# Pairwise interactions of 40 embeddings: 49 instead of 50 quads a chunk, look-ups in blocks of four units, an even step plan

## The edit

A chunk has 49 quads instead of 50. Each pair of groups now has 6 mixed tiles (`WINS`, pairs 1 to 4; pair 0 keeps its 3), so that the two mixed quads of a pair need only 7 of their 8 corners; the four corners that are free in pairs 1 to 4 take the four fields of group 3 against group 0, and that quad is gone. The tiles are filled by 13 or 14 copies instead of 6 (`runs_of`), 60 a chunk instead of 30. The first mixed quad of a pair stands four quads after the odd group's first one instead of two: group 5 is first used at quad 11 and mixed at 15, group 7 at 23 and 27, group 9 at 39 and 43, group 3 at 4 and 8. Twos start anew in each chunk, so each chunk opens with a cycle of one quad. Look-ups of chunks 2 and 3 are 3 groups each, and in chunks 1 and 2 they come as two units a quad (six parts), 4 units a two, in 6 twos a chunk. Layer 1's steps come in batches of 3, 2, 2. Counted: chunks 1 and 2 have 1 cycle of one quad with 3 steps, 16 twos with steps, 6 twos with look-ups and 2 twos with neither; chunk 3 has one of the last kind. Each gather has its own mark. Units have 7 slots, and `MADE_AHEAD` has them made 8 to 1 quads ahead, the even ones by ACT; the ring of POOL's DMAs (`dynamic_dma_scratch_size`) is set to 4096 bytes; `zs` has 12 tiles instead of 14, `eT` 3 more slots.

```diff
+WINS = {1: {0: (1, 2, 3, 4), 2: (1, 3, 4, 5), 3: (1, 4, 5, 6), 4: (1, 5, 6, 7), 5: (0, 1, 6, 7), 6: (0, 1, 2, 7), 7: (0, 1, 2, 3)},
...
+def pair_quads(p):
...
+    blocks = [(mover % Q, c + mover // Q, ("mix", p, WIN_TILES[p].index(fields)) if mover < 2 * Q - 1 else ("group", c))
+              for mover, fields in WINS[p].items()]
+    loser = next(mover for mover in range(Q) if mover not in WINS[p])
+    return [[blocks[-1]] + blocks[Q - 1:-1], [(loser, 3, ("group", 0))] + blocks[:Q - 1]]
...
-        of_g = [[(r, g, ("group", other)) for r in range(Q)] for other in range(c)]
-        quads += of_c + of_g[:2] + both + of_g[2:]
+        of_g = [[(r, g, ("group", other)) for r in range(Q)] for other in range(c) if (g, other) != (3, 0)]
+        early = 1 if p == 1 else Q
+        quads += of_c[:Q - 1] + (pair_quads(1) if p == 2 else []) + of_c[Q - 1:] + of_g[:early]
+        quads += (pair_quads(p) if p != 1 else []) + of_g[early:]
...
-HOT_COUNT = (4, 4, 4, 2)
+HOT_COUNT = (4, 4, 3, 3)
...
-HOT_SLOTS = 4
+HOT_SLOTS, FIRST_UNITS = 7, 4
...
-            starts = list(range(0, len(tile) - 1, 2)) if t > 1 else [0, 4] if at < 2 else [0]
+            starts = [0] + list(range(len(tile) % 2 + 2, len(tile) - 1, 2))
...
-CYCLES = [(0,)] + [(at, at + 1) for at in range(1, TOTAL - 1, 2)] + [(TOTAL - 1,)]
+CYCLES = []
+for t in range(CHUNKS):
+    CYCLES += [(t * QUADS,)] + [(t * QUADS + n, t * QUADS + n + 1) for n in range(1, QUADS, 2)]
...
-                blocks += [(hots[batch[-1][3]], u) for u in range(0, UNITS, 2)]
+                blocks += [(hots[batch[-1][3]], u) for u in range(0, UNITS, FIRST_UNITS)]
...
-                sides[at].append(("hot", h, u))
-                sides[at + 1].append(("hot", h, u + 1))
+                for unit in range(u, u + FIRST_UNITS):
+                    sides[at + (unit - u) // 2].append(("hot", h, unit))
...
-UNITS_FROM = 7
+UNITS_FROM = 6
...
-    return [g > 1 and u == 5, ((h - HOT_COUNT[0]) * UNITS + u) % 3 > 0, u % 2 == 1][min(t, 2)]
+    return [g > 1 and u == 5, ((h - HOT_COUNT[0]) * UNITS + u) % 3 > 0, u % 2 == 0][min(t, 2)]
...
-MADE_AHEAD = 4
+MADE_AHEAD = (8, 5, 7, 4, 6, 3, 5, 1)
...
-PARTS_AT = [0, 6, 11]
+PARTS_AT = list(range(GATHERS))
...
-        eT = sb("eT", [PART, ET_SLOTS + len(MIXES), CHUNK])
+        eT = sb("eT", [PART, ET_SLOTS + MIX_SLOTS, CHUNK])
...
-        zs = sb("zs", [PART, 2, KT, CHUNK])
+        zs = sb("zs", [PART, Z_SLOTS, CHUNK])
...
+                for k, fields in enumerate(WIN_TILES[p] if p > 0 else []):
+                    for slot, field, count in runs_of(fields):
+                        row = EMB * (field % Q)
+                        sp.dma_start(eT[EMB * slot:EMB * (slot + count), ET_SLOTS + k, :],
+                                     eT[row:row + EMB * count, slot_of(t, 2 * p + field // Q), :]).then_inc(mixed, 16)
...
-                        dve.wait_ge(mixed, 16 * 2 * len(MIXES) * (t * len(MIXED) + mixed_of(n)))
+                        dve.wait_ge(mixed, 16 * (t * sum(COPIES) + sum(COPIES[:mixed_of(n) + 1]) - COPIES[0]))
...
-    nc = bacc.Bacc("TRN2", target_bir_lowering=False, num_devices=1)
+    nc = bacc.Bacc("TRN2", target_bir_lowering=False, num_devices=1, dynamic_dma_scratch_size=4096)
```

More of the change, by code:

```diff
@@ L32, with runs_of @@
 MIXES = ((0, 1, 1, 1), (0, 0, 0, 1), (1, 1, 0, 0))
+WINS = {1: {0: (1, 2, 3, 4), 2: (1, 3, 4, 5), 3: (1, 4, 5, 6), 4: (1, 5, 6, 7), 5: (0, 1, 6, 7), 6: (0, 1, 2, 7), 7: (0, 1, 2, 3)},
[3 rows of a table added]
+WIN_TILES = {p: [fields for mover, fields in wins.items() if mover < 2 * Q - 1] for p, wins in WINS.items()}
+MIX_SLOTS = 2 * Q - 2
+def runs_of(fields):
+    runs = []
+    for slot, field in enumerate(fields):
+        if runs and field == runs[-1][1] + runs[-1][2] and field % Q:
+            runs[-1][2] += 1
+        else:
+            runs.append([slot, field, 1])
+    return runs
+def pair_quads(p):
+    c, g = 2 * p, 2 * p + 1
+    if p == 0:
+        mix = [("mix", p, k) for k in range(len(MIXES))]
+        return [[(0, g, ("group", c)), (1, g, mix[2]), (2, c, mix[1]), (3, c, mix[1])],
+                [(0, c, ("group", g)), (1, c, mix[0]), (3, g, ("group", g)), (2, g, mix[2])]]
+    blocks = [(mover % Q, c + mover // Q, ("mix", p, WIN_TILES[p].index(fields)) if mover < 2 * Q - 1 else ("group", c))
+              for mover, fields in WINS[p].items()]
+    loser = next(mover for mover in range(Q) if mover not in WINS[p])
+    return [[blocks[-1]] + blocks[Q - 1:-1], [(loser, 3, ("group", 0))] + blocks[:Q - 1]]
 def plan_quads():
@@ L40, in plan_quads @@
         c, g = 2 * p, 2 * p + 1
-        mix = [("mix", p, k) for k in range(len(MIXES))]
-        both = [[(0, g, ("group", c)), (1, g, mix[2]), (2, c, mix[1]), (3, c, mix[1])],
-                [(0, c, ("group", g)), (1, c, mix[0]), (3, g, ("group", g)), (2, g, mix[2])]]
         of_c = [[(r, c, ("group", other)) for r in range(Q)] for other in range(c)]
-        of_g = [[(r, g, ("group", other)) for r in range(Q)] for other in range(c)]
-        quads += of_c + of_g[:2] + both + of_g[2:]
+        of_g = [[(r, g, ("group", other)) for r in range(Q)] for other in range(c) if (g, other) != (3, 0)]
+        early = 1 if p == 1 else Q
+        quads += of_c[:Q - 1] + (pair_quads(1) if p == 2 else []) + of_c[Q - 1:] + of_g[:early]
+        quads += (pair_quads(p) if p != 1 else []) + of_g[early:]
     return quads
@@ L53, in fields_of @@
         return [tile[1] * Q + q for q in range(Q)]
+    if tile[1] > 0:
+        return [2 * tile[1] * Q + field for field in WIN_TILES[tile[1]][tile[2]]]
     return [(2 * tile[1] + side) * Q + q for q, side in enumerate(MIXES[tile[2]])]
@@ L84, in last_quad @@
     return [n for n in range(QUADS) if g in groups_of(n)][-1]
+COPIES = [2 * len(MIXES)] + [sum(len(runs_of(fields)) for fields in WIN_TILES[p]) for p in range(1, GROUPS // 2)]
 MIXED = [[n for n in range(QUADS) if mixed_of(n) == p] for p in range(GROUPS // 2)]
@@ L93 @@
 PAIR_BANKS = 3
+Z_SLOTS = 12
 TRANSPOSE_AHEAD = 1
@@ L162, in plan_sides @@
         hots = [h for h, (t_, _) in enumerate(HOTS) if t_ == t + 1]
-        twos = range(t * QUADS + 1, (t + 1) * QUADS, 2)
+        twos = [cycle[0] for cycle in CYCLES if t * QUADS <= cycle[0] < (t + 1) * QUADS]
         blocks = []
@@ L681, in _ @@
             rest(2, 0)
-            for u in range(HOT_SLOTS):
+            for u in range(FIRST_UNITS):
                 make_unit(2, u)
@@ L802, in mlp @@
                     last = pe.matmul(banks[out_tile], [w1s, w2s][layer][:, k, m * PART:(m + 1) * PART],
-                                     [zs[:, t % 2, k, :], h1s[:, k % M1, :]][layer], start=k == 0, stop=end)
+                                     [zs[:, (t * KT + k) % Z_SLOTS, :], h1s[:, k % M1, :]][layer], start=k == 0, stop=end)
                 else:
```

29 lines of the change are left out of this document (16 added, 13 removed), and 3 rows, old and new, of the table WINS.

## The program it belongs to

```python
NUM_FIELDS = 40
_I_IDX, _J_IDX = np.triu_indices(NUM_FIELDS, k=1)
e = jnp.stack([tbl_0[ids[:, 0]], ..., tbl_39[ids[:, 39]]], axis=1)      # 2048 x 40 x 32
z = jnp.einsum('bke,kef,bkf->bk', e[:, _I_IDX, :], W, e[:, _J_IDX, :])  # W: 780 x 32 x 32
h = jnp.concatenate([z, dense_ctx], axis=1)                             # 796 columns
h = jnp.maximum(h @ W_top1 + b_top1, 0.0)                               # 512
h = jnp.maximum(h @ W_top2 + b_top2, 0.0)                               # 256
y = h @ W_top3                                                          # 1
```

## Baseline

| | us |
|---|---|
| median of 3 runs | 658.86 |
| lowest, highest | 657.85, 658.96 |
| span of the profiled execution | 861.5 |
| its PE busy | 747.6 |
| its DVE busy | 540.2 |
| its POOL busy | 402.1 |
| its ACT busy | 241.3 |

### One profiled run, no edit

The page is one execution under the profiler, slowest core; times in us unless marked ns, Lnnn a source line. Parts: engine busy times, 40 slices in busy tenths (PEclk is TensorE's granted clock), DMA queues, the critical chain, the costliest instruction groups (busy, mean ns, idle before and its releaser), DMA issues.

```text
span 861.5 us, 11435 instructions
## 1 busy us (share of the span) xinstructions
PE 747.6 (87%) x4928; PEld 222.9 (26%) x4928; DVE 540.2 (63%) x513; ACT 241.3 (28%) x181; POOL 402.1 (47%) x423
## 2 busy tenths in 40 slices
PE   4768886898889799998899999799988979998998
PEld 1212221222222122222222222222222222222333
DVE  6666665686557566574656658665656665775840
ACT  3524643756123234434302233400000000000002
POOL 6735463454526356446445645454645645453000
PEclk9979997998979889899998889999999989998999
DMA  8712202011201202010111010100110110100100
GB/s 264 254 32 70 70 11 60 17 34 46 72 26 29 69 8 63 18 32 12 46 46 47 11 45 11 45 11 8 48 45 11 48 45 11 46 11 7 37 1 1
DMA packets 26963, 38.08 MB, mean 44 GB/s; under 512 B 9552, under 2 KB 16352, under 8 KB 26784
## 3 DMA queue, kind: packets, MB, share of 16 engines
q1 hardware_dynamic: 13568, 30.49, 10.8%
q0 software_dynamic: 13312, 6.84, 5.3%
q10 hardware_dynamic: 32, 0.01, 0.0%
HBM read 22.36 MB, written 0.01 MB: 26 GB/s over the span
## 4 chain that ended last, share of the span: by engine, by line
PE 63%; another core or an unknown queue 16%; DVE 9%; ACT 7%; issue 3%; DMA 1%; DVEq 0%; SPq 0%; ACTq 0%
PE tps L729 24%; PE zps L751 17%; PE mlp_ps L802 12%; DVE prods L707 8%; PE mlp_ps L782 7%; PE tps L802 3%; ACT hot L561 3%; ACT hot L564 3%; DMA zs<-in_hot_table 1%; ACT zs L530 0%; ACT parts L553 0%; PE zps L738 0%; ACT eT L579 0%; DVE hot L650 0%
## 5 line engine op out<-in xcount | busy, mean ns | idle before, releaser
L707 DVE TENSOR_TENSOR prods<-tps,eT 128x1024 f32<-128x1024 f32 x400 | 469.6, 1218 | 264.6 <-PE tps L729 141.4
L514 POOL DMA_INDIRECT rows<-in_table,idx x416 | 401.5, 965 | 381.7 <-DVE prods L707 257.4
L729 PE MATMUL tps<-eT,weights 32*128 32x512 f32 x1600 | 302.0, 677 | 62.8 <-DVE prods L707 42.3
L751 PE MATMUL zps<-prods,select 128*32 128x512 f32 x1600 | 224.7, 652 | 13.5 <-ACT zs L530 10.6
L729 PEld LDWEIGHTS tps<-eT,weights 32*128 32x128 f32 x1600 | 87.1, 194 | 231.2 <-DVE prods L707 113.7
L782 PE MATMUL mlp_ps<-hot,parts 128*32 128x512 bf16 x1344 | 113.3, 421 | 27.8 <-issue 10.8
L561 ACT ACTIVATE hot<-ids,minus_code 128x2048 bf16<-128x2048 int16 x47 | 93.8, 1995 | 67.3 <-PE mlp_ps L782 46.6
L802 PE MATMUL mlp_ps<-zs,w1s 128*128 128x512 f32 x182 | 94.3, 649 | 6.8 <-ACT eT L579 6.8
L564 ACT ACTIVATE hot<-hot,ones 128x2048 bf16<-128x2048 bf16 x47 | 94.1, 2002 | 1.5
L751 PEld LDWEIGHTS zps<-prods,select 128*32 128x32 f32 x1600 | 38.7, 112 | 178.4 <-issue 112.0
L530 ACT ACTIVATE zs<-zps 128x512 f32<-128x512 f32 x28 | 16.7, 597 | 211.5 <-PE zps L751 123.3
(11 more groups left out here) (29 smaller groups left out, 50.1 us busy)
## 6 DMA issues: line engine op xcount, KB each, us to landing
eT<-eT SPq DMA_DIRECT2D x38, 192.0 KB
ids<-in_hot_ids SPq DMA_DIRECT2D x14, 512.0 KB
rows<-in_table,idx POOLq DMA_INDIRECT x416
eT<-eT SPq DMA_DIRECT2D x38, 128.0 KB
eT<-eT SPq DMA_DIRECT2D x38, 64.0 KB
zs<-in_hot_table SPq DMA_DIRECT2D x4, 512.0 KB, 7.9
w1s<-in_w SPq DMA_DIRECT2D x1, 1792.0 KB
weights<-in_wt SPq DMA_DIRECT2D x1, 960.0 KB
```

What stands on the lines that cost most here:

```text
L514: pool.indirect_dma_start(rows[:, k % ROW_SLOTS, m * EMB:(m + 1) * EMB], None, table, bass.IndirectOffsetOnAxis(ap=idx[:, g, t, m:m + 1], ...
L707: dve.tensor_tensor(prods[:, at % PROD_SLOTS, 2 * half:2 * half + 2, :], tps[:, (2 * at + half) % PAIR_BANKS, :, :], tiles, ALU.mult).then ...
L729: last = pe.matmul(tps[:, (2 * at + half) % PAIR_BANKS, bank, :], weights[part, n, :], eT[part, slot_of(t, g), :], start=True, stop=True)
L751: last = pe.matmul(zps[EMB * r:EMB * (r + 1), :], select[:, off:off + EMB], prods[:, at % PROD_SLOTS, bank, :], start=kt < KT - 1 and slot ...
```

## Forecast, written ahead of the run

PE was taken as the bound in twos with steps, PE and DVE level with look-ups, DVE with a transpose as well. Terms -8.4 + 0.3 + 2.6 - 1.3 - 1.3 + 0.2 = -7.9 from 658.86 gave 651.0 us, range 645.5 to 657.0.

## Timing with the edit

Run time went down by 0.92%.

The changed kernel takes **652.46 us** (median of four runs, 650.84 to 653.26), the kernel before 658.36 us beside it. The ratio is 0.9908, with a 95% interval of 0.9891 to 0.9926. The forecast was 651.0: faster, but by 7.9 us where 5.9 were measured.

A forecast was written before the change was run, and what follows sets the result against it.

The forecast's parts named there:

- Quads, -8.4: All chunks: one quad less a chunk, four in all, each 2.09 us on PE, so -8.4 us.
- three cycles of one quad: Chunks 1 to 3: cycles of a single quad cost 1.07 + 0.88 + 0.19 against 2.09, +0.2 us.
- Chunk 0, -1.3: Two empty twos (quads 5 and 6, 49 and 50) replaced by ones with look-ups: -0.8 and -0.5, so -1.3 us.
- Rival E: Some wait of the new order, a cycle of one quad or an `mlp_ps` drain, takes back the 8 us: 658.5; 4%.
- The head, 0: Before the first product: same instructions but for one small DVE addition to ids, so it stays, 0.
- Copies, 0: Mixed tiles: 14 copies take 8.7 or 11.2 us on SP's queue, just covered by five quads of at least 11.75: 0.
- rival A: Copies of the mixed tiles come late and the kernel is slower: cost 18 us, 669 us in all; 7%.
- B: POOL's gathers fall behind in chunk 0, so DVE stands at groups 7, 8 and 9: +2 to +6, 655 us; 12%.
- D: POOL's smaller DMA ring is full, so gathers wait for earlier ones to land: 790 us or more; 3%.
- Marks, slots, ring, 0: POOL's marks and smaller DMA ring cost 0; seven unit slots gain 0, with up to -5 for the range.
- rival C: DVE's waits for slots and its surplus are on the path in undisturbed executions too: another -3 to -5, 647 us; 14%.
- The missing 8 us: Whole kernel before: the sum gave 651, 1% under the median 658.86; the missing 8 us were taken as unchanged.

The follow-up runs named there:

- the clean trace of before: The kernel before run once more with no edit, for a trace in which no stretch stands still: 658.41 us in a single run.

## Afterwards

### Why the prediction came out as it did

**Quads, -8.4: right.** From quad 49 to the end the kernel needs 487.4 before and 480.6 after. By the measured twos: four quads at 2.09, -8.4; look-up twos 12 x 6.72 + 12 x 4.18 against 24 x 5.43, +0.5 (forecast +0.3); five twos with nothing at 4.58 to 4.65 against 4.18, +2.1 (+2.6); DVE's surplus 0.2 against 2.1, -1.9 (-1.3); three cycles of one quad, +0.9 (+0.2). Sum -6.8, as the trace has it. The forecast of the same terms, with its -1.3 for chunk 0 left out, is -6.6. The mechanism of each term is the one forecast, but that the sum fits to 0.2 is in part luck: the terms are off by +0.2, -0.5, -0.6 and +0.7. What the list leaves out is small and cancels too, +0.6 in the last quads and the tail against -0.7 at the start of chunk 1, where the kernel before lost that much (the last 0.5 of the forecast's -1.3 lay there). The most mis-sized term is the cycle of one quad: a transform and a reduce that stand alone cost 1.19 and 0.99, and I had taken for both the lengths that they have within a run of blocks. There is also a slip in the look-up term: 2 x (1.07 + 0.88 + 0.11 + 6 x 0.22) is 6.76 and not 6.7, which makes the term +1.0, the sum -7.2 and the forecast 651.7; measured are 6.72 and +0.5.

**Chunk 0, -1.3: wrong in sign.** The step was that two empty twos "are replaced by ones with look-ups: -0.8 and -0.5". They were, but I costed the look-ups of chunk 0 as PE's work alone and didn't ask where a group ends and the next begins. With the look-ups started one quad earlier the turn falls within twos, and PE waits 3.0 us for ScalarE there, not 1.4. The stretch is 119.3 to 119.8 long in three traces of 49 quads, against 118.2 (three of five) or 119.9 and 120.4; the experiment with moved turns brings it to 117.7, and late copies account for another 0.4 of the changed kernel's 119.5. Rival E named this wait ("a drain of `mlp_ps` after a block of four units"), at the wrong place and as an all or nothing of 8 us.

**The head, 0: wrong by 0.7 to 1.3**, from a cause that is open. The step was that head and tail hold the same instructions and stay. They do, but in the head the same instructions waited longer for their data.

**Copies, 0: right to 0.4 us.** The issue pitch is 0.64, just where rival A's own sum (11.75 - 2.8) / 14 says that it decides where DVE runs at its limit. The landing, 2.8 from the issue's start in the forecast, is 1.4 to 3.7 from the last issue's end. In one set of 16 the copies are indeed late, by 0.8 us; "no idle time of DVE ahead of a first mixed quad" did not come true there, and 0.4 us of it reach PE. The experiment with twice the issues shows that the cover is needed: with it too short DVE stands for 76.1 us, so rival A was a matter of numbers and not of principle.

**Gathers: rivals B and D did not come.** No transpose waits for its rows (0.0 in the page above), and the run with the late first gather shows 3.8 us of room. Gathers follow at 1.25. My reading that a unit beside a gather costs it 0.15 us was from a row in which the two overlap for only 0.26; in the changed kernel's trace the 26 gathers that have a whole unit beside them take 1.17 by the median in place of 0.94.

**Marks, slots, ring, 0: right.** Ring and marks are measured at 0. The slots weren't tried by themselves, but the clean trace of before shows 0.0 us of idle time ahead of the 65 units on DVE, so rival C's reason was not there: the 18.7 us of the earlier trace rows belonged to the disturbed execution.

**The missing 8 us** of my reconciliation are explained in kind. The head had been read from the disturbed trace, 36 us to the first product, where the clean one has the first transform at 24.9; that hid a shortfall elsewhere. It lies mostly in chunk 0: quads 0 to 4 take 24.4 us, not 20, and the twos with four and five parts 5.1 to 6.2, for DVE's transposes and units and for the turns, not 5.0 and 5.2.

So -6.8 in the rest, about nothing (where before had its late copies) to +1 in chunk 0 and +0.7 to +1.3 in the head make -4.5 to -6.1, against 5.9 less by the medians (4.9 to 7.2 by the interval). The 2 us too many of the forecast are chunk 0 and the head, not the quads.

### What to carry to other kernels

Where one engine is busy without a gap, a sum over its instruction groups forecasts the change well: here -6.6 for -6.8. Where blocks share one bank or one buffer, list the places at which one user ends and the next begins before moving them: a plan that only shifts work by one step can put each such turn where the drain is late. Test a change of many parts by taking out its main part: here the rest, thought to be neutral, cost 4 us and hid in a good result. And take a transfer's time to landing from the transfers in question: a single load in the head stood for the copies here, and the copies spread from 1.4 to 3.7 us.
